# Tridiagonalization: products with their moving columns repeated eight times, adds over 128 rows, filler for every chunk count

## The diff under test

The products L331 read their 4 moving columns 8 times over (32 columns) and write a result 8 times as wide, of which one copy is read. The tile of the turned pairs has 128 rows instead of 32, the rest of them zeros, and the adds run over all 128 rows. Filler now runs with 4 chunks too, and its amounts with the other chunk counts are altered; it is left out beside an add, and with 4 chunks in the step that turns. The burst of 8192 filler columns at step 130 moves to step 2. With 4 chunks the first transposes of a turn are put earlier, between the other work of their step.

```diff
--- before.py
+++ after.py
@@ -194,8 +194,9 @@
     ES, XS, RS, X3, X4 = 32, 33, 67, 101, 135
     SLOTS, RIGHT = 67, 35
     T1 = 5
-    FILL = {4: (0, 0, 0), 3: (1024, 1024, 768), 2: (1280, 1024, 640), 1: (1280, 768, 640)}
-    OPEN, OPENINGS = 8192, (130, 256, 384)
+    FILL = {4: (512, 512, 768), 3: (768, 768, 768), 2: (1024, 768, 640), 1: (1280, 768, 512)}
+    WIDE = 8
+    OPEN, OPENINGS = 8192, (2, 256, 384)
     with ExitStack() as ctx:
         (set_up, split1_done, rest_ready, split2_done, split_done, cols_ready, parts_ready, sums_ready, sums_copied,
          root_done, s_ready, column_ready, x_ready, xm_ready, corner_ready, rows_ready, ce_ready, ax_ready,
@@ -217,7 +218,7 @@
         cols = sb("cols", 2, C, LAG)
         EE = sb("EE", N, 2)
         filler = sb("filler", N, dt=BF)
-        vwT = ctx.enter_context(nc.sbuf_tensor("h_vwT", [2 * LAG, 2, N], F32))
+        vwT = ctx.enter_context(nc.sbuf_tensor("h_vwT", [P, 2, N], F32))
         TT = m.urow[:].rearrange("p l n -> p (l n)").rearrange("p (k t) -> p k t", t=9)
         spare = m.x[:].rearrange("p b c f -> p (b c f)")
         splits = [[spare[:, (3 * q + i) * 2 * N:(3 * q + i + 1) * 2 * N].bitcast(BF).rearrange("p (c n) -> p c n", c=C)
@@ -230,7 +231,8 @@
         vwp = ctx.enter_context(nc.psum_tensor("h_vwp", [P, N], F32))
         PS1 = sums[:, 0:SLOTS]
         PS2 = sums[:, 256:256 + 3 * T1 * C].rearrange("p (i q) -> p i q", i=3)
-        AX4 = axp[:, 0:4 * C].rearrange("p (c t) -> p c t", t=4)
+        AXW = axp[:, 0:4 * WIDE * C].rearrange("p (c w t) -> p c w t", t=4, w=WIDE)
+        AX4 = AXW[:, :, 0, :]
         PSE = unitp[:, 0:2 * RIGHT]
         turned = lambda i, K: vwp[i * 2 * LAG:i * 2 * LAG + K]
         sides = lambda t: t.rearrange("p (a b) -> p a b", a=2)[:, :, 0:2 * LAG]
@@ -283,22 +285,24 @@
             for c in range(C):
                 nc.tensor.matmul(A[:, c, :], m.ident[:], m.lap[:, c, 0:N], start=True, stop=True, skip_group_check=True)
 
-            def turn(blk, c0):
-                lo, hi = region(blk - 1)
+            def may_turn(blk):
                 upto = min(blk * LAG, STEPS)
                 pe.wait_ge(g_ready, upto)
-                if blk > 1:
-                    pe.wait_ge(turned_taken, 2 * (blk - 1))
-                for c in range(c0, C):
-                    t = nc.tensor.transpose(turned(0, hi - lo)[:, c * P:(c + 1) * P], XV[:, c, lo:hi], m.ident[:])
-                t.then_inc(turned_ready, 1)
                 pe.wait_ge(other_ready, upto)
                 pe.wait_ge(pair_ready, upto)
                 if blk > 1:
                     pe.wait_ge(turned_taken, 2 * (blk - 1))
-                for c in range(c0, C):
-                    t = nc.tensor.matmul(turned(1, hi - lo)[:, c * P:(c + 1) * P], WV[:, c, lo:hi], m.ident[:], start=True, stop=True)
-                t.then_inc(turned_ready, 1)
+
+            def turn(blk, side, chunks):
+                lo, hi = region(blk - 1)
+                for c in chunks:
+                    out = turned(side, hi - lo)[:, c * P:(c + 1) * P]
+                    if side:
+                        t = nc.tensor.matmul(out, WV[:, c, lo:hi], m.ident[:], start=True, stop=True)
+                    else:
+                        t = nc.tensor.transpose(out, XV[:, c, lo:hi], m.ident[:])
+                    if c == C - 1:
+                        t.then_inc(turned_ready, 1)
 
             def fill(columns):
                 for at in range(0, columns, N):
@@ -306,7 +310,7 @@
                     nc.tensor.matmul(vwp[:, 0:w], filler[:, 0:P], filler[:, 0:w], start=True, stop=True, skip_group_check=True)
 
             def add(c, blk, lo, hi):
-                K = 2 * min(LAG, STEPS - (blk - 1) * LAG)
+                K = P if blk < blocks else 2 * (STEPS - (blk - 1) * LAG)
                 return nc.tensor.matmul(A[:, c, lo:hi], vwT[0:K, 0, c * P:(c + 1) * P], vwT[0:K, 1, lo:hi],
                                         start=False, stop=True, skip_group_check=True)
 
@@ -328,8 +332,8 @@
 
                 def multiply(some):
                     for r, c, i in some:
-                        t = nc.tensor.matmul(AX4[:, r, :], splits[version(k) % 2][i][:, c, r * P:(r + 1) * P],
-                                             XVb[:, c, 2 * XS + 1::68], start=(c == c0 and i == 0), stop=(c == C - 1 and i == 2))
+                        t = nc.tensor.matmul(AXW[:, r], splits[version(k) % 2][i][:, c, r * P:(r + 1) * P],
+                                             XVb[:, c, 2 * XS + 1::68].unsqueeze(1).broadcast_to([P, WIDE, 4]), start=(c == c0 and i == 0), stop=(c == C - 1 and i == 2))
                     return t
 
                 def products_may_start():
@@ -351,13 +355,22 @@
                     pe.wait_ge(turned_taken, 2 * b)
                     if first(k - 2) < c0:
                         add(c0 - 1, b, (c0 - 1) * P, c0 * P)
-                fill(FILL[C - c0][0])
+                adds = [c for c in range(c0, C) if b and place(c, b) == j]
+                halves = [any(live(b) > 2 or half == (c == C - 1) for c in adds) for half in range(2)]
+                fill(0 if halves[0] else FILL[C - c0][0])
+                chunks = range(first(k - 1), C) if b and j == 0 else ()
+                early = len(chunks) == C - c0 == C
+                if early:
+                    may_turn(b)
+                    turn(b, 0, chunks[:1])
                 update(b, j, c0, 0)
                 pe.wait_ge(corner_ready, k + 1)
                 pe.wait_ge(dots_ready, k + 1)
                 nc.tensor.matmul(PS2[:, :, T1 * c0:], m.ones[:], P2[:, :, c0:, :].rearrange("p i c t -> p i (c t)"),
                                  start=True, stop=True).then_inc(pv_ready, 1)
-                fill(FILL[C - c0][1])
+                fill(0 if early or halves[1] else FILL[C - c0][1])
+                if early:
+                    turn(b, 0, chunks[1:2])
                 update(b, j, c0, 1)
                 if k + 1 < STEPS:
                     pe.wait_ge(y_ready, k + 2)
@@ -366,12 +379,16 @@
                     cr, r = divmod(k + 2, P)
                     nc.tensor.matmul(sides(PSE), m.ident[:, r:r + 1].broadcast_to([P, P]), sides(XV[:, cr, 0:2 * RIGHT]),
                                      start=True, stop=True).then_inc(rows_ready, 1)
-                fill(OPEN if k in OPENINGS else FILL[C - c0][2])
-                if b and j == 0:
-                    turn(b, first(k - 1))
+                fill(OPEN if k in OPENINGS else 0 if early else FILL[C - c0][2])
+                if chunks:
+                    may_turn(b)
+                    turn(b, 0, chunks[2:] if early else chunks)
+                    turn(b, 1, chunks)
             pe.wait_ge(parts_ready, STEPS + 1)
             nc.tensor.matmul(PS1[:, ES:RIGHT], m.ones[:], parts[:, ES:RIGHT], start=True, stop=True).then_inc(sums_ready, 1)
-            turn(blocks, C - 1)
+            may_turn(blocks)
+            turn(blocks, 0, (C - 1,))
+            turn(blocks, 1, (C - 1,))
             pe.wait_ge(turned_taken, 2 * blocks)
             add(C - 1, blocks, (C - 1) * P, N).then_inc(outer_ready, 1)
 
@@ -510,7 +527,7 @@
 
             v.memset(minus_half[:], -0.5)
             v.memset(TT[:, :, 2:5:2], 1.0)
-            for t in (XV, WV, P2, CX, m.refl, m.tau, unitp):
+            for t in (vwT, XV, WV, P2, CX, m.refl, m.tau, unitp):
                 v.memset(t[:], 0.0)
             v.tensor_copy(filler[:].rearrange("p (c f) -> p c f", c=C), m.w["L1_gnn_W"][:].unsqueeze(1).broadcast_to([P, C, F]))
             v.memset(m.off[:], 0.0).then_inc(set_up, 1)
```

## The program it belongs to

```python
deg = jnp.sum(A, axis=0) + jnp.sum(A, axis=1) - jnp.diagonal(A)
d_inv_sqrt = jnp.where(deg > 0, jax.lax.rsqrt(deg), 0.0)
L_norm = d_inv_sqrt[:, None] * (jnp.diag(deg) - A) * d_inv_sqrt[None, :]
_, U = jnp.linalg.eigh(L_norm)
agg = jnp.einsum('mn,bnd->bmd', U.T, features)
h = jax.nn.relu(agg @ W1 + b1)
return jnp.einsum('nm,bmd->bnd', U, h @ W2 + b2)
```

## Baseline

| what | before |
|---|---|
| median of 3 runs | 3764.06 us (3758.56 to 3767.33) |
| profiled execution | 3763.15 us, span 3761.2 us |
| TensorE busy | 3040.4 us (81%) |
| VectorE busy | 3063.1 us (81%) |
| GpSimd busy | 1237.5 us (33%) |
| filler, L306 | 755.2 us in 2588 products |
| products, L331 | 425.9 us in 11514 products |
| mean granted TensorE clock | 0.793 |

### Its profile

The page is one execution under the profiler, slowest core; times in us unless marked ns, Lnnn a source line. Parts: engine busy times, 40 slices in busy tenths (PEclk is TensorE's granted clock), DMA queues, the critical chain, the costliest instruction groups (busy, mean ns, idle before and its releaser), DMA issues. The chain is left out here.

```text
span 3761.2 us, 82984 instructions
## 1 busy us (share of the span) xinstructions
PE 3040.4 (81%) x23141; PEld 1950.2 (52%) x23141; DVE 3063.1 (81%) x19677; ACT 966.6 (26%) x4260; POOL 1237.5 (33%) x4977
## 2 busy tenths in 40 slices
PE   5888888999999888888887657897979446779885
PEld 4666666555555444444446544454445235657533
DVE  7888888888888999989887888899989968953363
ACT  1222222222222333334344010111111013224303
POOL 2444444444445666667774110110000000001001
PEclk6555555668677999999998578998989778889967
DMA  2000000000000000000002000000000000000001
GB/s 66 2 2 2 2 2 2 2 2 2 2 2 2 2 2 2 2 2 2 2 2 71 1 1 1 1 1 1 1 0 1 0 0 1 0 1 1 1 1 45
DMA packets 23058, 21.99 MB, mean 6 GB/s; under 512 B 3024, under 2 KB 21328, under 8 KB 22096
## 3 DMA queue, kind: packets, MB, share of 16 engines
q1 hardware_dynamic: 22608, 16.81, 1.4%
HBM read 12.61 MB, written 4.19 MB: 4 GB/s over the span
## 5 line engine op out<-in xcount | busy, mean ns | idle before, releaser
L306 PE MATMUL h_vwp<-h_filler 128*128 128x512 bf16 (+2 forms) x2588 | 755.2, 387 | 0.0
L331 PEld LDWEIGHTS h_axp<-h_XV,x 128*128 128x128 bf16 x11514 | 435.0, 107 | 101.0 <-POOL h_XV L388 76.4
L937 PE MATMUL d_acc<-d_h,U 128*128 128x512 f32 x1024 | 463.9, 596 | 0.0
L331 PE MATMUL h_axp<-h_XV,x 128*128 128x4 bf16 x11514 | 425.9, 169 | 31.5 <-POOL h_XV L388 16.2
L397 POOL TENSOR_TENSOR h_root<-urow,h_minus_half 128x1 f32<-128x1 f32 x510 | 277.9, 545 | 375.0 <-DVE urow L563 374.9
L414 ACT ACTIVATE urow<-urow 128x1 f32<-128x1 f32 x510 | 103.6, 203 | 1092.6 <-DVE urow L587 1092.6
L367 PE MATMUL h_unitp<-h_XV,ident 128*128 128x64 f32 x1018 | 257.9, 344 | 144.0 <-POOL h_XV L407 143.5
L367 PEld LDWEIGHTS h_unitp<-h_XV,ident 128*128 128x128 f32 x1018 | 195.2, 238 | 345.3 <-issue 213.0
L358 PEld LDWEIGHTS h_sums<-h_P,ones 128*128 128x128 f32 x1020 | 195.6, 238 | 230.3 <-issue 230.2
L937 PEld LDWEIGHTS d_acc<-d_h,U 128*128 128x128 f32 x1024 | 185.6, 191 | 196.7 <-issue 196.7
L358 PE MATMUL h_sums<-h_P,ones 128*128 128x60 f32 (+3 forms) x1020 | 240.2, 324 | 57.9 <-DVE h_P L541 39.3
(11 more groups left out here) (584 smaller groups left out, 7224.6 us busy)
## 6 DMA issues: line engine op xcount, KB each, us to landing
x<-in_x SPq DMA_DIRECT2D x16, 256.0 KB, 4.3
out<-x SPq DMA_DIRECT2D x16, 256.0 KB, 2.2
cut<-in_c_cut SPq DMA_DIRECT2D x1, 2304.0 KB, 10.1
adj<-in_adj SPq DMA_DIRECT2D x1, 1024.0 KB, 5.0
below<-in_c_below SPq DMA_DIRECT2D x1, 1024.0 KB, 7.8
neps<-in_c_neps SPq DMA_DIRECT2D x1, 1024.0 KB, 8.7
UT<-in_c_ramp SPq DMA_DIRECT2D x1, 1024.0 KB, 10.1
same<-in_c_same SPq DMA_DIRECT2D x1, 448.0 KB, 10.4
```

The costliest lines, as they stand in the source:

```text
L306: nc.tensor.matmul(vwp[:, 0:w], filler[:, 0:P], filler[:, 0:w], start=True, stop=True, skip_group_check=True)
L331: t = nc.tensor.matmul(AX4[:, r, :], splits[version(k) % 2][i][:, c, r * P:(r + 1) * P], XVb[:, c, 2 * XS + 1::68], start=(c == c0 and i = ...
L937: i = nc.tensor.matmul(acc, m.mixT[:, c, r * P:(r + 1) * P], src[:, :, c, :], start=False, stop=(c == C - 1), skip_group_check=True)
```

## On the chip

Change in run time: +8.4%.

The kernel became slower: 4080.03 us (median of 4 runs, 4076.92 to 4081.65) against 3763.22 us for the kernel before, also in 4 runs. The ratio is 1.084, 95% interval 1.082 to 1.086.

A forecast was written before the change was run, and what follows sets the result against it. VectorE was taken to carry the chain, its large wait being for TensorE's sums. Taking 25 us off the first quarter and 38 off the second, 3764 less 63 gave about 3700 us, range 3645 to 3760.

The forecast's parts named there:

- the wider products cost little: Tridiagonalization products: 40 take 1.22 us at the lower clock, 30 ns each with four columns, about what 32 columns need.
- one large wait of VectorE, that for the sums: VectorE's wait for the sums of L346: 36.5 us of 500 in the first quarter, 41.6 of 400 in the second.
- the clock: Wider products and new filler raise TensorE's clock, shortening waits for sums: 25 us off with four chunks, 38 with three.
- The adds over 128 rows: At block boundaries, adds with 128 rows and no filler beside them should keep the clock up; no separate size given.
- The rival that was named: Clock does not stay up with four chunks: step 4.9 us against 4.1, kernel about 3810 us; slower 0.16.

## Review

### Why the prediction was wrong

About 3700 us was forecast, 63 us faster; the kernel took 4080 us, 317 us slower.

**The step that failed first: "the wider products cost little".** It set 30 ns for a product of 4 columns beside the time that 32 columns of the filler would need at the lower clock, and found them alike. But the filler's columns are neighbours in memory, and the 32 columns of a product are 4 columns 136 bytes apart, read 8 times over. A product with them takes 57 ns from start to start where one of 4 columns takes 27 ns. It takes this at either level of the clock: 40 of them took 2.44 us at 0.50 and also right after the opening burst, at the upper level. With two widths measured, the price of one column is an estimate: (57 - 27) / 28 = 1.07 ns if every added column costs the same, 57 / 32 = 1.8 ns if the reading of the columns sets the whole spacing.

When two of every three products read 32 neighbouring columns instead, with as many columns and weight loads as before, a round of three took 112 ns instead of 170; with 4 neighbouring columns read 8 times over it took 110 ns. So neither the number of columns nor the repetition is slow. What is left is the distance between the columns. The neighbouring ones also lay in another tile, and neighbours in the same tile were not run; but the scattered products kept their 57 ns whether or not another engine read their tile at the time.

The page "SBUF — State Buffer" of the Trainium skill (section "Door 1: The DMA port swizzle") says that successive reads run at full rate within a 16-byte line and pay when they cross into another. The runs here agree: 136 bytes cost a product 57 ns, neighbours leave it at about 28 ns. They do not show at which distance the cost begins. The page "TensorE: Matmul & The Clock Gate" of the Trainium skill (section "Wait — 56ns, not 53.3ns?") gives 25 ns between products of 32 columns at the upper clock. That is near the 28 ns for neighbouring columns, measured here at the lower clock, and does not hold for scattered ones.

**This is the main cause of the loss.** With 4 columns in place of 32 and all else of the change kept, the kernel took 3842 us: 238 of the 317 us are the wide products. Put alone into the kernel before, they cost 245 us. A 4-chunk step has 48 of them, 48 x 30 ns = 1.4 us, and a quiet one (without adds or turns) went from 4.07 to 5.5 us with them alone. The forecast knew one large wait of VectorE, that for the sums. The products made a second one, because VectorE needs them in the middle of its step:

```profile
308.88 0.21 DVE L607 SCALAR_TENSOR_TENSOR h_den<-urow,h_root,h_lead 128x1 f32<-128x1 f32 x1
310.24 0.19 DVE L558 TENSOR_TENSOR h_P<-h_axp,h_XV 128x32 f32<-128x32 f32 x1 [1.15 <-PE h_axp L335]
```

This is VectorE in one 4-chunk step after the change (start, time, line, and in brackets the wait): 1.15 us of idleness for the products, where before it had none there. Before, the last 40 products of a step ran from 307.07 to 308.29 us and VectorE read them at 308.32, without a wait and with next to no slack to hide a doubling:

```profile
308.32 0.19 DVE L541 TENSOR_TENSOR h_P<-h_axp,h_XV 128x32 f32<-128x32 f32 x1
```

**The second step that failed: the clock.** The forecast took 25 us off with 4 chunks and 38 with 3 for a higher clock. With 4 chunks it averaged 0.52 after the change and 0.54 with narrow products and the same filler; only 0.58 and 0.60 were reached in the two runs where two thirds of the products read neighbouring columns. TensorE was busy nearly all the time (771.97 of 783 us), so a full engine in the profile was not enough.

With 3 chunks less filler had been given in exchange for the wide products (2304 columns a step for 2816). Both halves of this exchange were measured. With the wide products alone and the filler of before, the clock rose from 0.72 to 0.81, and the stage still took 52 us longer. With the smaller filler it fell to 0.54 with wide products and to 0.52 with narrow ones. Only with neighbouring columns in two thirds of the products did the smaller filler do, at 0.80 and 0.76 in two single runs; the stage then took 524 and 532 us against 553 before. Those runs leave work out of the result, so they show a clock, not a usable kernel.

The adds over 128 rows were to keep the clock up at block boundaries. The runs do not bear this out. With no filler in the 4-chunk steps the clock was 0.50 from 77 to 815 us with these adds in place. With narrow products and the filler of before for 3, 2 and 1 chunks, the three steps of a 3-chunk block that add had 0.85, 0.53 and 0.50, against 0.96, 0.87 and 0.68 before. Whether the adds or the filler left out beside them did this was not separated.

**What else the change cost.** With narrow products and the filler of before for 3, 2 and 1 chunks, the kernel took 3777 us, 0.4% above the kernel before. With narrow products the cut in filler had thus cost about 60 us: 73 us above the kernel before on the same chip with it, 14 us without. About 20 us stayed in the 4-chunk stage (613 us for 592), where filler runs at the lower clock; the adds, the spread turns and the early burst are in these 20 us as well. With wide products the filler of the 4-chunk steps cost 26 us of their stage (787 us against 761 without it).

**The rival that was named** had the right side and the wrong size. It said that the clock would not rise with 4 chunks and priced the step at 4.9 us of TensorE work, 3810 us in all. The clock did stay low, but the step took 5.8 us, because the rival kept 1.5 us for the products too; they took 2.7 us (48 x 57 ns). Its 4.9 us were also too much for what it meant: with narrow products and this filler at the lower clock a quiet step took 4.40 us. It had added up the times of groups that overlap. Nor do its numbers meet: 0.8 us more in each of 128 steps would be about 100 us, and it added 46. The chance given to slower, 0.16, was too small: the price of the products rested on the filler's pitch, and the filler reads its columns in another pattern.

**What stays open.** Whether more filler would hold the upper clock with 4 chunks was not tried, nor were the 128-row adds and the spread turns alone; with narrow products and the old amounts the clock with 3 chunks, 0.68, was no better than the 0.72 of before. Why TensorE kept the lower clock while the profile showed it busy is not shown either.

### What to carry to other kernels

Before a matrix product is widened, look at how its moving columns lie in memory: the spacing of a product on neighbouring columns is no price for one on scattered columns, and reading scattered columns again is paid for each time, though it adds no data. Price filler at the clock that the stage has now, and ask what it costs if the clock stays there. When useful products are widened to replace filler, check that they run at the filler's rate. Here a product took 57 ns for 32 columns, where two filler products of 512 took 1.01 us at the lower clock, and the filler that was taken away was missed.

### What the runs showed of the hardware that was not expected

A product with 32 moving columns made of 4 that lie 136 bytes apart took 57 ns from start to start at both levels of the granted clock, while two groups of 512 neighbouring bf16 columns took 1.01 us at the lower level and 0.59 us at the upper. A stage in which TensorE was busy 98.6% of the time had a mean clock of 0.52 over 783 us, and a burst of 16 filler products lifted it for about one step only. With the same count of products and the same filler, the 3-chunk stage had 0.54 with scattered columns, and 0.80 and 0.76 in the two runs where two of three products read neighbouring ones.
